# 128 rows for every gather and scatter, one transfer per table write, and a step's last eight tiles without plain pieces

### What does this kernel compute?

```python
h = relu(layernorm(x)); x = x + gcn2(h, src, dst, edge_weight)   # two GCN layers with self loops
h = relu(layernorm(x)); x = x + sage2(h, src, dst)               # two SAGE layers, ELU between
h = relu(layernorm(x)); x = x + mpnn(h, src, dst, edge_attr)     # gated messages, update MLP, layer norm
h = relu(layernorm(x))                                           # propagation, deg counts a self loop
x0 = h
for _ in range(16):
    h = 0.9 * segment_sum(norm * h[row], col) + 0.1 * x0
out = x + h
```

### What was edited?

The buffers behind the gathers and scatters get 128 partitions, and the three more rows are filled: indices of gathers with 0, of scatters with 1 << 20, which lies beyond the bound and is dropped. The destination rows of a table grow from 125 to 128 per tile, and a group of tiles is written by one transfer of 128 partitions, where it was one of 112 and one of 13; the semaphore counts follow. `tiles_at` spreads 92 of a step's 100 tiles over the plain pieces; the other eight come at the step's end without pieces between them. A wait of VectorE now counts by `s_hb` itself.

```diff
-SROW = P * T1
+SROW = PG * T1
...
-        XD = sb("XD", [P, T1, F])
-        HD = sb("HD", [P, T1, F])
+        XDG = sb("XDG", [PG, T1, F])
+        HDG = sb("HDG", [PG, T1, F])
+        XD, HD = XDG[0:P], HDG[0:P]
...
-        STEP_V, PAUSE_V = PAIR_V * PAIRS_G // GROUP, 6
+        STEP_V, PAUSE_V, QUIET = PAIR_V * PAIRS_G // GROUP, 6, 2 * CH
...
-            return min(GROUP * TICKS, int(k * TICKS + max(0, f - PAUSE_V) * TICKS // (STEP_V - PAUSE_V)))
+            return min(GROUP * TICKS, int(k * TICKS + max(0, f - PAUSE_V) * (TICKS - QUIET) // (STEP_V - PAUSE_V)))
...
+            sp.wait_ge(s_pad, 1)
             sp.dma_start(ei[:], edges.rearrange("j p t -> p j t")).then_inc(s_const, 16)
...
-                wide(sp, group(tabD[k], b), group(HD, b), s_tb[b])
+                sp.dma_start(group(tabD[k], b), group(HDG, b)).then_inc(s_tb[b], 16)
...
-                gp.indirect_dma_start(HD[:, t, :], None, x,
-                                      bass.IndirectOffsetOnAxis(ei[:, 0, t:t + 1], 0)).then_inc(s_xs[t // KT], 16)
+                gp.indirect_dma_start(HDG[:, t, :], None, x,
+                                      bass.IndirectOffsetOnAxis(eig[:, 0, t:t + 1], 0)).then_inc(s_xs[t // KT], 16)
...
-                        gp.wait_ge(s_tb[b], turn.at(s_tb[0], GROUP * 32, 32 * (5 + i)))
+                        gp.wait_ge(s_tb[b], turn.at(s_tb[0], GROUP * 16, 16 * (5 + i)))
...
-                                          HD[:, t, :], None, bounds_check=NN - 1, oob_is_err=False)\
+                                          HDG[:, t, :], None, bounds_check=NN - 1, oob_is_err=False)\
...
+            V.memset(eig[:], 0).then_inc(s_pad, 1)
...
+            V.memset(HDG[:, T:T1, :], 0.0)
+            V.memset(mrowg[:], 0.0)
+            V.memset(didx[:], 1 << 20)
...
-                            dve.wait_ge(s_hb[b], turn.at(s_tb[0], GROUP * 32, 32 * (5 + i)))
+                            dve.wait_ge(s_hb[b], turn.at(s_hb[0], GROUP * 32, 32 * (5 + i)))
```

More of the change, by code:

```diff
@@ L70, in gnn_kernel @@
         ident = sb("ident", [P, P])
-        ei = sb("ei", [P, 4, T], I32)
+        eig = sb("eig", [PG, 4, T], I32)
+        ei = eig[0:P]
         ef = sb("ef", [P, 4, T1])
@@ L85, in gnn_kernel @@
         sqd = sb("sqd", [P, T1])
-        mrow = sb("mrow", [P, T1, 2])
+        mrowg = sb("mrowg", [PG, T1, 2])
+        mrow = mrowg[0:P]
         mg = mrow[:, 0:T, :]
@@ L89, in gnn_kernel @@
         sidx = sb("sidx", [PG, T], I32)
-        didx = sb("didx", [P, T1], I32)
+        didx = sb("didx", [PG, T1], I32)
         HB = sb("HB", [T, 2, F])
@@ L94, in gnn_kernel @@
         pcol = sb("pcol", [P, 1])
-        bidx = sb("bidx", [P, 1], I32)
+        bidx = sb("bidx", [PG, 1], I32)
         has_b = sb("has_b", [P, 1])
@@ L106, in spread @@
         def spread(b):
-            return XD[:].rearrange("p t f -> p (t f)")[:, b % 3 * SB * P:(b % 3 + 1) * SB * P]
+            return XD.rearrange("p t f -> p (t f)")[:, b % 3 * SB * P:(b % 3 + 1) * SB * P]
         PT = [ctx.enter_context(nc.psum_tensor(f"PT{i}", [128, 512], F32)) for i in range(2)]
@@ L133, in gnn_kernel @@
         s_init = sem("s_init")
+        s_pad = sem("s_pad")
         s_zero = sem("s_zero")
@@ L567, in _ @@
             for b in range(NG):
-                sp.wait_ge(s_tb[b], 32 * (5 + STEPS))
+                sp.wait_ge(s_tb[b], 16 * (5 + STEPS))
             for b in range(NG - 1):
@@ L584, in _ @@
             for t in range(T):
-                gp.indirect_dma_start(HD[:, t, :], None, x,
-                                      bass.IndirectOffsetOnAxis(ei[:, 0, t:t + 1], 0)).then_inc(s_xs[t // KT], 16)
+                gp.indirect_dma_start(HDG[:, t, :], None, x,
+                                      bass.IndirectOffsetOnAxis(eig[:, 0, t:t + 1], 0)).then_inc(s_xs[t // KT], 16)
             gp.wait_ge(s_eq, T // SB)
             for t in range(T1):
-                rows = ei[:, 1, t:t + 1] if t < T else bidx[:]
-                gp.indirect_dma_start(XD[:, t, :], None, x, bass.IndirectOffsetOnAxis(rows, 0))\
+                rows = eig[:, 1, t:t + 1] if t < T else bidx[:]
+                gp.indirect_dma_start(XDG[:, t, :], None, x, bass.IndirectOffsetOnAxis(rows, 0))\
                     .then_inc(s_xd[group_of(t // CH)], 16)
@@ L595, in _ @@
                 gp.indirect_dma_start(nmap, bass.IndirectOffsetOnAxis(didx[:, t:t + 1], 0),
-                                      mrow[:, t, :], None, bounds_check=NN - 1, oob_is_err=False)\
+                                      mrowg[:, t, :], None, bounds_check=NN - 1, oob_is_err=False)\
                     .then_inc(s_maps, 16)
@@ L599, in _ @@
             for t in range(T):
-                gp.indirect_dma_start(mg[:, t, :], None, nmap,
-                                      bass.IndirectOffsetOnAxis(ei[:, 0, t:t + 1], 0)).then_inc(s_mapg[t // KT], 16)
+                gp.indirect_dma_start(mrowg[:, t, :], None, nmap,
+                                      bass.IndirectOffsetOnAxis(eig[:, 0, t:t + 1], 0)).then_inc(s_mapg[t // KT], 16)
             def gather(table, rnd, turn=None):
@@ L616, in _ @@
                 for b in range(NG):
-                    gp.wait_ge(s_tb[b], 32 * k)
+                    gp.wait_ge(s_tb[b], 16 * k)
                 gather(tab[k], k)
@@ L1463, in _ @@
             dve.drain()
-            V.tensor_scalar(didx[:], ef[:, 2, :], FAR, None, ALU.add)
+            V.tensor_scalar(didx[0:P, :], ef[:, 2, :], FAR, None, ALU.add)
             dve.drain().then_inc(s_deg, 1)
@@ L1811, in rest @@
                         b = STARTS.index(ch)
-                        dve.wait_ge(s_tb[b], turn.at(s_tb[0], GROUP * 32, 32 * (5 + i)))
+                        dve.wait_ge(s_tb[b], turn.at(s_tb[0], GROUP * 16, 16 * (5 + i)))
                         if b < NG - 1:
-                            dve.wait_ge(s_hb[b], turn.at(s_tb[0], GROUP * 32, 32 * (5 + i)))
+                            dve.wait_ge(s_hb[b], turn.at(s_hb[0], GROUP * 32, 32 * (5 + i)))
                     at = span(ch)
```

### What does the profiler show before the change?

One profiled execution on the slowest core, in us unless ns is written; L12 is line 12 of the kernel. 1 busy time (PEld: TensorE's weight loads), 2 busy tenths in 40 slices (PEclk: granted clock), 3 DMA queues, 4 the chain that ended last, 5 costly groups with the idle time before them and its releaser, 6 DMA issues.

```text
span 3987.6 us, 55972 instructions
## 1 busy us (share of the span) xinstructions
PE 2356.6 (59%) x13786; PEld 2022.9 (51%) x13786; DVE 2614.1 (66%) x9665; ACT 1697.7 (43%) x4065; POOL 2624.9 (66%) x2507
## 2 busy tenths in 40 slices
PE   4787318768878727556573747557375655747400
PEld 4566216756856516456463636546364654637400
DVE  5677754544534568869686878848778786967720
ACT  0456765542446545344443435324354524434300
POOL 7877784756743217667667676766767765766767
PEclk9777659578878858677675858668576766857555
DMA  5333233222221122232323232232322323232331
GB/s 111 101 111 76 60 81 91 60 69 73 60 61 45 45 76 69 72 101 77 103 70 107 63 105 76 70 104 74 106 63 83 97 72 99 77 99 66 96 74 28
DMA packets 159137, 316.16 MB, mean 79 GB/s; under 512 B 94496, under 2 KB 99404, under 8 KB 158317
## 3 DMA queue, kind: packets, MB, share of 16 engines
q1 hardware_dynamic: 62897, 161.40, 13.5%
q0 software_dynamic: 89760, 112.73, 12.5%
q10 hardware_dynamic: 6160, 38.40, 3.4%
HBM read 146.40 MB, written 164.81 MB: 78 GB/s over the span
## 4 chain that ended last, share of the span: by engine, by line
POOL 18%; PE 12%; issue 12%; DVE 9%; DMA 7%; ACT 2%; DVEq 2%; ACTq 1%; POOLq 0%; SPq 0%
POOL MG L611 15%; PE PS L954 4%; PE PA L1039 3%; DMA LX<-in_x 3%; PE PB L973 3%; POOL out L632 3%; DMA MG<-tab,sidx 3%; PE PT L964 2%; DVE bst L1281 2%; ACT LH L659 1%; DVE LH L1582 1%; DVE TE L1299 1%; DVEq L1817 1%; DMA tab<-HD 1%; DVE LX L1477 1%
## 5 line engine op out<-in xcount | busy, mean ns | idle before, releaser
L611 POOL DMA_INDIRECT MG<-tab,sidx x2000 | 1987.4, 994 | 1165.6 <-issue 939.9
L954 PE MATMUL PS<-MG,EQ 125*125 125x96 f32 x4200 | 853.2, 339 | 882.7 <-DMA MG<-tab,sidx 762.0
L954 PEld LDWEIGHTS PS<-MG,EQ 125*125 125x125 f32 x4200 | 777.1, 253 | 966.1 <-issue 751.0
L659 ACT ACTIVATE LH<-LX,lnv 125x96 f32<-125x96 f32 x1200 | 447.2, 455 | 685.1 <-DVE lnv L1267 684.8
L973 PE MATMUL PB<-W,UT 97*125 97x96 f32 x3202 | 486.2, 302 | 152.3 <-DVE UT L1302 110.8
L973 PEld LDWEIGHTS PB<-W,UT 97*125 97x125 f32 x3202 | 453.4, 215 | 210.6 <-issue 190.3
L1281 DVE BATCH_NORM_STATS2 bst<-LX 125x6 f32<-125x96 f32 x1620 | 347.0, 250 | 126.7 <-DMA LX<-in_x 115.1
L964 PE MATMUL PT<-ident,LH 125*96 125x125 f32 x1480 | 282.9, 326 | 234.9 <-ACT LH L659 119.1
L1039 PE MATMUL PA<-HT,W 96*96 96x250 f32 x1200 | 372.0, 415 | 0.0
L810 ACT ACTIVATE UT<-PA,W 96x500 f32<-96x500 f32 x352 | 235.9, 670 | 317.3 <-PE PA L1039 211.2
L1826 DVE TENSOR_TENSOR HD<-PS,HD 125x384 f32<-125x384 f32 x400 | 221.1, 553 | 209.5 <-PE PS L954 206.0
(11 more groups left out here) (212 smaller groups left out, 4032.3 us busy)
## 6 DMA issues: line engine op xcount, KB each, us to landing
tab<-HD SPq DMA_DIRECT2D x84, 840.0 KB
MG<-tab,sidx POOLq DMA_INDIRECT x2000, 2.5
LX<-in_x ACTq DMA_DIRECT2D x20, 840.0 KB
out<-LH ACTq DMA_DIRECT2D x20, 840.0 KB
tab<-LX SPq DMA_DIRECT2D x17, 840.0 KB
tab<-HD SPq DMA_DIRECT2D x21, 672.0 KB
tab<-LH SPq DMA_DIRECT2D x14, 840.0 KB
tab<-HD SPq DMA_DIRECT2D x84, 97.5 KB
```

The lines of the kernel that those rows point to most:

```text
L611: gp.indirect_dma_start(MG[:, t % SLOTS, 0:F], None, table, bass.IndirectOffsetOnAxis(sidx[:, t:t + 1], 0)).then_inc(done, 16)
L659: last = A.activation(H[:, k, :], X[:, k, :], func, bias=lnv[:, slot, 1, k:k + 1], scale=lnv[:, slot, 0, k:k + 1])
L954: last = PE.matmul(PS[unit(rnd, ch) % 2][0:P, k * F:(k + 1) * F], EQ[:, t, :], M[:, t % SLOTS, 0:F], start=True, stop=True)
```

### What were the times without the change?

| what | value |
|---|---|
| median of 3 runs | 4005.32 us (4001.2 to 4007.57) |
| profiled execution | 3989.73 us, span 3987.6 us, mean granted clock 0.711 |
| busy share PE, DVE, ACT, POOL | 59%, 66%, 43%, 66% |
| 1700 to 3790 us (steps) | PE 1245, DVE 1592, ACT 860, POOL 1437 us busy of 2090 |
| 3790 to 3988 us (final scatter) | PE 6, DVE 25, ACT 0, POOL 140 us busy of 198 |
| VectorE's first use of the gathered node map (L1668) | at 586.8 us, after 16.6 us idle that a transfer tab<-LX ended |
| two issues of one table write at a step's end (L398, L399) | 0.31 us at 2051.50, 0.40 us at 2051.86 |
| one load of plain rows on the chain of waits | 12.27 us at 2158.79 |

### What was expected?

GpSimd was taken to set the pace in the sixteen steps, with nothing beside the final scatters. Gains of 45 + 6 + 37 - 2 = 86 us led from 4005 to about 3920 us, range 3870 to 3968.

### What happened to the run time?

New time over old: 0.9837, so faster.

| | before | after |
|---|---|---|
| median | 4004.62 us (4001.2 to 4007.57, 4 runs) | 3940.82 us (3931.8 to 3943.59, 4 runs) |
| ratio | 1 | 0.9837, 95% interval 0.9819 to 0.9855 |
| span of the profiled execution | 3987.6 us | 3929.7 us |
| first gather of the sixteen steps begins | at 1474.75 us | at 1462.14 us |
| from there to the end of the last gather | 2317.8 us | 2292.3 us |

The kernel is 64 us faster by the medians. The profiled executions differ by 57.9 us, and the table shows where: 12.6 us in the first 1475 us, 25.5 us in the steps, 19.8 us behind the last gather. Each of these is one execution.

A forecast was written before the change was run, and what follows sets the result against it.

The forecast's parts named there:

- The pauses between steps: In the sixteen propagation steps, GpSimd's pauses at step ends shrink as the last eight tiles lose their plain pieces; 45 us.
- One transfer per table write instead of two: In each pause between steps, one table transfer fewer takes out an issue of some 0.4 us; 6 us in all.
- The final scatter: At the kernel's end, 101 scatters of 1363 ns each come down to the steps' gather time of 994 ns; 37 us.
- The setup's series: At the kernel's start, four series of the same kind give almost nothing, because their last use is not awaited.
- The fills of the three more rows: The new fills of the added buffer rows cost perhaps 2 us.
- The way to the slower side: In each step denser plain pieces expose another plain-row load, 12.27 us; 196 us lost, kernel about 4115 us; chance 0.05.

### Why was the prediction right in its total and wrong in its parts?

The forecast was 3920 us in a range of 3870 to 3968, and the kernel took 3940.8 us, 64 us less than before instead of 86. Two terms of the sum were too large, by some 27 and 17 us, and one that was put at nothing gave some 10 us, so the total came out nearer than its parts. **The main cause of the gain is the 128 rows**: with them alone, without the pacing and with two transfers per table write, the kernel took 3967.8 us against 4001.9, 34 us less. Some 20 us of that lie behind the last gather, in every trace, and some 10 us, less sharply, in the setup. The pacing alone gave 18 us (3984.3 against 4001.9), and taking it out of the changed kernel cost about as much (3958.5 against 3940.8, measured in another session). The one transfer gave some 6 us in the pauses. The three add up to 58 of the 64 us; the other 6 are less than the kernel before itself moved between sessions (medians of 3997.1 to 4004.6 us).

- **The pauses between steps, forecast as 45 us from the pacing: mis-sized; it gave some 18.** A pause is the time in which GpSimd stands still between a step's last gather and the next step's first. The argument let each of sixteen pauses (there are fifteen) shrink toward the shortest one seen. That fits the steps where TensorE keeps up with the gathers: six pauses of 11.5 to 16.1 us fell by 2.0 to 5.4 us each. In five of fifteen steps TensorE had 9 to 14 tiles left when the last gather landed, where it had 3 to 7 before, and these pauses stayed at 15.8 to 19.0 us; moving eight tiles behind the plain pieces there only moves work to the end. Even with the last eight tiles run in one go, without the pieces that the change leaves between them, these five stayed at 15.2 to 18.7 us and the kernel took 3947.6 us. The slack was read from 481.1 us of TensorE's waits for gathers, a sum over all steps; it is not there at those five step ends.
- **One transfer per table write instead of two, 6 us: right.** From the end of VectorE's last sum to the next gather, the fifteen pauses take 54.5 to 56.0 us in the three traces with two transfers and 46.7 to 51.4 us in the five with one, about 6 us less.
- **The final scatter, forecast as 37 us: mis-sized; it was 20.** It was taken that nothing runs beside the 101 scatters and that all take the mean of 1363 ns. But the first ran beside VectorE's last sums and took 18.59 us; the other hundred took 1.19 us each, and 0.97 with 128 rows. The idle time did shrink, as the forecast allowed: two waits of 2.69 and 2.79 us between scatters are gone. From the second scatter's start to the last one's end the series lost 27 us (154.1 to 127.3). Then 7 us came back: from the last scatter's end to the end of the program it is 3.7 to 3.8 us with 125 rows and 10.8 us with 128, in all eight traces. The difference is GpSimd's `DRAIN` at the end of the program, 1.95 us with 125 rows and 9.30 us with 128. With the final scatter alone back at 125 rows, the stretch behind the last gather took 195.3 us against 175.2 after the change and 195.0 before.
- **The setup's series, forecast as almost nothing: wrong, though what was read was true.** VectorE's first use of the node map still follows a table's transfer (15.8 us of waiting, 16.6 before), so nobody waits there for GpSimd. Yet the steps begin at 1462.1 to 1473.0 us in the five traces with 128 rows in all four series, and at 1474.8 and 1481.6 us in the two with 125, 10 us apart on average. With three of the series back at 125 rows the kernel took 3962.5 us, 35 us less than the kernel before in the same session where the whole change gave 64, and its steps began at 1498.7 us, later than in either of those two, so this run shows a loss but not the size of the gain. The step that failed was to take "not awaited" for "without effect". What lies between is open. From 230 to 360 us TensorE's granted clock, a mix of its two levels (1.2 and 2.4 GHz), was 0.79 before the change with 626 matmuls done, 0.87 with 656 after it, and 0.72 with 549 when the three series were put back. But with the pacing alone, and 125 rows, it was 0.83 with 652, and the steps began at 1481.6 us, later than before; with 128 rows and the one transfer but no pacing it was 0.79, and they began at 1471.6 us, 3 us earlier than before. So the clock in this stretch does not account for the gain by itself.
- **The fills of the three more rows, 2 us: not to be seen.** VectorE began its first statistics at 87.3 us, before at 88.2.
- **The way to the slower side did not come.** It was that denser plain work leaves one more load of plain rows uncovered in each step. The time from the first to the last gather of the steps fell from 2318 to 2292 us, and 24 of these 26 us are pauses, so no added waiting shows between the gathers of a step.

### What carries over to other kernels?

Before sizing a gain from a mean, look for its longest single piece, and before sizing it from a sum of waits, look at each place where the path is handed on: a wait that is long on the whole can be missing just there. Pacing that delays tiles to the end of a step helps only where the consumer has caught up with the gathers. A series of indirect transfers that nobody waits for can still go with a later start of what follows. Putting it back alone showed a loss here, but one larger than the gain, so the size has to be read from several traces of each kind.

### What did the runs show of the hardware?

Three rows fewer made an indirect transfer slower to issue: with 125 rows a gather of the setup kept GpSimd busy 1.21 us and a final scatter 1.19, with 128 rows 0.95 and 0.97. The software queue also moved fewer packets, 80,096 instead of 89,760, for the same or more rows.

GpSimd's last `DRAIN` behind the final scatter is the longer one with 128 rows, though the last scatter's rows had landed 1.1 us after its end and the `DRAIN` begins at 1.3 us. Here it is before the change and after it; it takes 9.30 us in all five traces whose final scatter has 128 rows, and 1.95 us in all three with 125. Why is open.

```profile
L44 POOLq DRAIN  x1: 1949/1949/1949, 3985.4 to 3985.4; - x1
```

```profile
L44 POOLq DRAIN  x1: 9304/9304/9304, 3920.1 to 3920.1; - x1
```

The first scatter takes 18.5 to 18.6 us in every trace. Here it is after the change, beside VectorE's last sums, in the timeline:

```profile
3767.08 23.24 DVE L1869 SCALAR_TENSOR_TENSOR HDG<-HDG,sqd,XDG 125x96 f32<-125x96 f32 x101 [8.54 <-DMA XDG<-x]
...
3772.70 18.49 POOL L637 DMA_INDIRECT out<-HDG,didx  x1 [18.26 <-DVE HDG L1869]
3791.50 0.99 POOL L637 DMA_INDIRECT out<-HDG,didx  x1 [0.30 <-issue]
```

VectorE ends at 3790.32 us and the scatter at 3791.19. The Trainium skill, SBUF — State Buffer, section "SBUF: two separate sides", says that GpSimd cannot write the descriptors of its transfers while a VectorE instruction holds the port pair that the two share; the trace agrees, with 18.49 us for a scatter that otherwise takes 0.97. No run moved the scatters away from these sums.
